# Attention and experts on eight cores: a tile's values ahead of the transposes of its inverse sums, and these emptied behind all four exponentials

**Profiler page.** One profiled execution on the slowest core, in us unless ns is written; L12 is line 12 of the kernel. 1 busy time (PEld: TensorE's weight loads), 2 busy tenths in 40 slices (PEclk: granted clock), 3 DMA queues, 4 the chain that ended last, 5 costly groups with the idle time before them and its releaser, 6 DMA issues.

```text
span 150.1 us, 3214 instructions; the slowest of 8 cores (149.0 to 150.1 us)
## 1 busy us (share of the span) xinstructions
PE 137.9 (92%) x1147; PEld 111.2 (74%) x1147; DVE 108.1 (72%) x332; ACT 90.2 (60%) x239; POOL 72.6 (48%) x82
## 2 busy tenths in 40 slices
PE   6987799996999989999998999999999999999960
PEld 4656688873787757877676679999988888887840
DVE  1675879985765585989899679628958354868783
ACT  3067468999793786878988372046776426473221
POOL 0255986999767553920194175320583032460221
PEclk9999999999999999999999999999999999999998
DMA  5899965600000000079800000130005100000034
GB/s 145 176 270 336 327 213 160 259 7 0 4 0 0 0 7 0 2 223 261 349 16 0 0 4 0 70 87 4 2 4 158 52 4 0 0 0 0 0 137 143
DMA packets 5487, 12.84 MB, mean 86 GB/s; under 512 B 1096, under 2 KB 2376, under 8 KB 5088
## 3 DMA queue, kind: packets, MB, share of 16 engines
q1 hardware_dynamic: 5328, 12.32, 26.8%
q0 software_dynamic: 144, 0.33, 0.8%
HBM read 11.58 MB, written 1.06 MB: 84 GB/s over the span
## 4 chain that ended last, share of the span: by engine, by line
PE 70%; DVE 8%; POOL 8%; ACT 6%; DMA 3%; issue 2%; DVEq 0%; SPq 0%; POOLq 0%
PE s_bank L656 12%; PE t_bank L684 11%; PE t_bank L656 6%; PE y_bank L549 5%; PE y_bank L684 4%; PE s_bank L511 4%; PE t_bank L520 4%; DMA x_all<-early 3%; POOL xn L1044 3%; PE t_bank L455 3%; PE t_bank L524 3%; PE t_bank L458 3%; PE t_bank L463 3%; PE y_bank L559 2%; DVE s_bank L1234 2%
## 5 line engine op out<-in xcount | busy, mean ns | idle before, releaser
L814 ACT ACTIVATE probs<-s_bank,neg_max 128x208 f32<-128x208 f32 x64 | 27.6, 450 | 8.8 <-DVE neg_max L1234 8.3
L1234 DVE CUSTOM_DVE_ANT_0 s_bank<-s_bank,mask_sb 128x208 f32<-128x208 f32 x64 | 22.4, 403 | 10.7 <-PE s_bank L511 10.6
L1122 POOL TENSOR_TENSOR wu_lo<-wu_raw,wu_hi 128x512 fp32r<-128x512 f32 x8 | 10.7, 1348 | 23.8 <-ACT wu_hi L760 15.4
L814 ACT ACTIVATION_READ_ACCUMULATOR probs<-s_bank,neg_max 128x1 f32 x64 | 14.1, 220 | 0.0
L656 PE MATMUL s_bank<-x2T_hi,wd_hi 128*128 128x256 f32 (+1 forms) x36 | 11.9, 331 | 0.0
L656 PE MATMUL s_bank<-x2T_lo,wd_hi 128*128 128x256 f32 (+1 forms) x36 | 11.5, 319 | 0.0
L656 PE MATMUL s_bank<-x2T_hi,wd_lo 128*128 128x256 f32 (+1 forms) x36 | 11.4, 318 | 0.0
L511 PE MATMUL s_bank<-kT,qT 32*64 32x208 f32 x256 | 10.5, 359 | 1.0 <-issue 0.8
L1225 DVE COPY pT_rest<-t_bank 80x512 f32<-80x512 f32 x16 | 10.8, 674 | 0.7 <-PE t_bank L524 0.7
L684 PE MATMUL t_bank<-wu_hi,h_hi 128*128 128x512 f32 x27 | 10.6, 394 | 0.2 <-DVE h_lo L1444 0.2
L1444 DVE TENSOR_TENSOR h_lo<-h_sb,h_hi 128x512 fp32r<-128x512 f32 x8 | 6.0, 756 | 6.7 <-ACT h_hi L760 6.6
(11 more groups left out here) (220 smaller groups left out, 404.1 us busy)
## 6 DMA issues: line engine op xcount, KB each, us to landing
wu_raw<-wu SPq DMA_DIRECT2D x1, 2304.0 KB, 13.7
w_raw<-early SPq DMA_DIRECT2D x6, 256.0 KB, 6.6
wd_raw<-wd SPq DMA_DIRECT2D x1, 1536.0 KB, 7.7
wo_raw_sb<-early SPq DMA_DIRECT2D x1, 1024.0 KB, 10.5
x_all<-early SPq DMA_DIRECT2D x3, 256.0 KB, 4.6
wd_raw<-wd SPq DMA_DIRECT2D x1, 768.0 KB, 6.0
comb_wide<-comb_rows_dram SPq DMA_DIRECT2D x3, 256.0 KB, 4.0
out_rows<-x_all SPq DMA_DIRECT2D x3, 256.0 KB, 2.0
```

The lines of the kernel that those rows point to most:

```text
L814: nc.scalar.activation(probs[:, c % 2, g, :], s_bank[g][:, 0:WINDOW], ACT.Exp, bias=neg_max[:, c % 2, g:g + 1], scale=-1.0, accum_out=row_ ...
L1122: nc.gpsimd.tensor_tensor(wu_lo[:, e % BUFS, :], wu_raw[:, e, :], wu_hi[:, e % BUFS, :].bitcast(F32), ALU.subtract).then_inc(wu_lo_ready, 1)
L1234: nc.vector.tensor_tensor_reduce(out=s_bank[g][:, 0:WINDOW], in0=s_bank[g][:, 0:WINDOW], in1=mask_sb[:, c // REP, :], scale=-SCALE, scalar ...
```

**Timings so far.**

- time, median of 3: 152.5 us (151.82 to 152.56)
- profiled execution: its time / span of the slowest core: 151.92 us / 150.1 us
- spans of the cores: 149.0 to 150.1 us
- busy: PE / DVE / ACT / POOL: 137.9 / 108.1 / 90.2 / 72.6 us
- chain that ended last: PE 70%, DVE 8%, POOL 8%, ACT 6%, DMA 3%
- granted TensorE clock, slowest core: 0.996

**Computes.**

```python
# x: (2, 2048, 512) f32; 16 heads of 32, 4 key/value heads; window 128, 16 meta tokens
x = x + layernorm(attention(layernorm(x)) )       # q, k, v with bias, rope on q and k
#   attention, per chunk of 128 queries:
scores = einsum('bhqd,bhkd->bhqk', q_c, k_c) * scale    # keys: 16 meta + the window
attn = softmax(where(allowed, scores, -inf))
y_c = einsum('bhqk,bhkd->bhqd', attn, v_c)              # then y @ Wo + bo
x = x + layernorm(ffn(layernorm(x)))              # 8 experts, top 2, and a shared one
```

**Modification.** In slots 5, 9 and 13 TensorE issues the values ahead of the inverse sums' transposes. ScalarE copies the transposed inverse sums out behind the slot's fourth exponential, where it did so behind the second. The last tile, behind the slots, is as it was.

```diff
             for c in SLOTS:
                 scores(c)
                 if c % REP == 1 and c > REP:
+                    values(c // REP - 1)
                     inverse_transposes(c // REP - 1)
-                    values(c // REP - 1)
                 if c:
                     p_transposes(c - 1)
...
                 exps(c, range(KV // 2))
-                if c % REP == 1 and c > REP:
-                    empty_inverses(c // REP - 1)
                 if c in EMPTIED_AMID:
                     empty_p(c - 1)
                 exps(c, range(KV // 2, KV))
+                if c % REP == 1 and c > REP:
+                    empty_inverses(c // REP - 1)
                 if c and c % REP == 0:
                     widen_inverses(c // REP - 1)
```

**Forecast.** TensorE is nearly gapless, but from 74.31 to 80.84 us the chain that ended last runs on VectorE. Tile 2 delays it 0.7 us, 0.6 taken at the end: 152.5 + 0.6 = 153.1 us, range 152.4 to 153.8.

**Effect.** New time over old: 1.0046, so close to no change.

The changed kernel takes 152.83 us (median of 13 runs, 152.4 to 154.22), the kernel before 152.13 us (median of 13, 151.7 to 152.72): a ratio of 1.0046, 95% interval 1.0024 to 1.0068, so 0.7 us slower. A second comparison gave 153.04 against 152.37 us, and a ratio of the runs to each other of 1.0025 (1.0001 to 1.0049). Ratios and mean spans here leave out the few executions in which cores ran at a lower granted clock (0.82 to 0.84 instead of 0.99 in one of 165.95 us).

The account below looks back on a forecast made before the run.

Parts of the forecast that it names:

- The sum in slot 13: Tile 2: values wait for v_rest until about 71.1 us; scaling near 74.4 instead of 73.36, pT_rest copy near 75.0.
- 0.6 us of 0.7 reaches the end: After tile 2: of 0.7 us delay on the VectorE chain from the pT_rest copy, 0.6 us lengthens the whole time.
- In tile 1 nothing is won: Tile 1: TensorE waits 0.52 us for a pT_main copy that values and transposes both need, so the swap gains nothing.
- the move of ScalarE's copy: Inverse sums' copy goes behind two more exponentials; in tile 2 its 0.59 us end near 74.3, before scaling near 74.4.

**Why the prediction was right, and the steps that missed.**

The forecast was 0.6 us slower, 153.1 us; it measured 0.7 us slower (152.83 against 152.13 us), and 0.67 us at the second norm of tile 1 in the traces. The 153.1 us lie 0.3 us too high because they were counted from 152.5 us, the median of three runs, where thirteen give 152.13. Places in the traces are told in us behind the start of the transposes of the last normalised input tile, core by core. By the point:

- **The main cause.** In slot 13 the values of tile 2 need the second half of v, whose copy by VectorE (`v_rest`) ended 0.4 us behind the scores in the kernel before. In either order the values start 0.35 or 0.36 us behind the end of that copy, so what the change moves is the transposes, from the time ahead of the values to behind them. Before, TensorE filled that time with them; with the values first it stands idle for 0.74 us, and everything behind the values comes later: transposes, ScalarE's copy, and the scaling by 1.02 us. VectorE runs the scaling ahead of the copy of the probabilities' rest. That copy used to wait for its own transposes, which takes up 0.33 us; the other 0.69 us delays it, at the head of a stretch of some 6 us in which VectorE has hardly a gap, and that ends in the second norm of tile 1: +0.67 us (44.52 to 45.20 us), and the same +0.67 at the next tile's norm. With tile 2 put back and the others left changed the norm came at 44.35 to 44.41, and with the values of tile 2 reading an older half of v, so that they don't wait for it, at 44.37 to 44.41 (each on the cores without the standstill told below).
- **The sum in slot 13 came out, but with two misses that cancel.** I had put the values, the scaling and the copy of the probabilities' rest at 71.1, 74.4 and 75.0 us of the core shown before, that is at 35.7, 39.0 and 39.6 us (its input tile's transposes start at 35.36 us); the traces of the changed kernel show 35.78, 39.03 and 39.64 us. But I had the values start 0.15 us behind the end of the `v_rest` copy (71.1 against 70.95 us). They start 0.35 us behind it in the kernel before (71.30 us) and 0.36 us in the changed one (71.80 against 71.44 us), and so TensorE idles for 0.74 instead of some 0.5 us. That this doesn't show in the three times is luck: the scores and the `v_rest` copy themselves came 0.17 us sooner, by the gain that I had put at nothing.
- **"0.6 us of 0.7 reaches the end" was a guess for slack.** In the traces 0.67 us stays at the norm, slightly more. The runs' times can't judge it: the medians give 0.7 us twice, the ratio of the second comparison 0.4 us, the mean span of all cores 0.5 us.
- **"In tile 1 nothing is won" missed.** In slots 5 to 9 0.17 us is won (the second norm of tile 0 at 29.78 instead of 29.95): TensorE waits 0.42 instead of 0.52 us for the same copy of probabilities, and the copy itself ends some 0.05 us sooner. It comes from TensorE's order (29.79 with the order alone changed, 29.95 with ScalarE's copy alone moved). It pays back a part of tile 2's loss: against the kernel with tile 2 put back, tile 2 costs 0.83 us (45.20 against 44.37).
- **Which half of the change costs.** The prediction took the move of ScalarE's copy as a part of the way to the scaling; in fact it adds nothing. With TensorE's order alone changed, the scaling and the norm are as late as in the whole change (39.03 and 45.20). With ScalarE's copy alone moved, the scaling is 0.37 us late, but the copy of the probabilities' rest 0.03 us, since that had waited for its transposes. By their times alone these two kernels can't be told apart (152.62 and 152.54 against 152.38 us).
- **What the prediction didn't see** is a standstill of TensorE in slot 14, 0.5 to 1.6 us on some cores in most traces, the kernel before included. It moves the time of the slowest core by as much as the change does: with tile 2 put back three of eight cores had it in the trace, and the kernel's median time was 0.4 us longer than before though its other cores were 0.15 us ahead. Both kernels have it (2 of 16 cores before, 5 of 16 after), too few to say that it comes equally often; so a part of the 0.7 us may be its. The mean span over all cores is 0.5 us longer after (150.31 against 149.81 us). That this is less than 0.67 us may be the standstill's doing too: where TensorE goes on at the same time the norm comes at the same time in both kernels (TensorE at 40.37 and the norm at 45.14 on a core before, 40.33 and 45.17 on one after), so that such a core hides the change.

The Trainium skill, "PSUM — Partial Sum Buffer", section "Engine vs sequencer instructions", says that the queues of ScalarE and VectorE are strictly first in, first out, and that matmuls keep program order. The traces agree: with TensorE's order alone changed ScalarE stood idle for 1.54 us at a copy that waited for its transposes, though the scores and maxima of the third exponential behind it were there, and the `pT_rest` copy stood behind the scaling in every trace of the changed order.

**What to carry to other kernels.**

Work that fills the time while an engine waits for another's copy is not interchangeable with the work that needs the copy: before two blocks are swapped, look up for every tile what each of them waits for, as only one of three tiles may lose. A later result costs nothing as long as what its reader does next waits for something else (0.37 us of delay came out as 0.03), and from there on it costs all that this wait doesn't cover (1.02 us came out as 0.69). When the slowest of eight cores is the metric, compare cores from a common event of their own: outside the standstill the traces of one kernel then mostly agree to some hundredths of a microsecond, where the times scatter by 1 us.

**What the runs showed that I had not expected.**

TensorE stands still amid the transposes of slot 14, with no semaphore to explain it: 16 of 64 core traces show 0.54 to 1.55 us of it (eight cores in each of eight profiled executions), and six more show 0.26 to 0.29 us. It is always at one place of the program, behind the second transpose; with two waits taken out of the program ahead of it, it was seen behind the third. So it hangs on the count of instructions, not on data. It comes at a time when 3 MB of the experts' weights are being loaded or have just been, but how busy that load keeps the DMA engines doesn't tell the cores apart: between 70 and 74 us its queue took 66% to 98% of them in eight traces with a standstill and 52% to 95% in six without.

What does tell them apart is one packet among those that the profile calls "instruction", of 16384 bytes on queue q8 (worked out from the packets' start and length in each trace; us behind the start of the last input tile's transposes). On the 39 cores on which it had ended by 38.60 us there is no standstill. On 25 cores it ended at 38.62 to 39.96 us, and 22 of these have one, the 16 long ones among them; TensorE goes on 1.20 to 1.60 us behind the packet's end. The three others all belong to the kernel with TensorE's order alone changed, in which TensorE starts slot 14's transposes at 40.34 us, 0.7 us later than in the changed kernel. So TensorE is most likely held by instructions that come late. That the weights' load makes them late is argued and not shown: the starts of this packet scatter over 6.7 us from core to core, those of the packet ahead of it in the queue, before the load, over 1.7 us. No run took the load away, so this cause stays open.

The Trainium skill, "Runtime: NRT & Kernel Launch", section "Instruction fetch mechanics", says that a sequencer fetches its instructions by DMA in blocks of 16 KiB and that crossing into a new one is mostly hidden; the fixed place and the packet's size agree with blocks, and here it was not always hidden.
